# Last mixture-of-experts stage: row numbers in two halves, and each pair's rows written ahead of later transposes

## The edit

The row numbers are made in two halves of 16 experts each. The marks, the counting matmuls, the packing and the turning of the first half are done first; the weights are finished between packing and turning of the first half; the second half follows after the first half's row numbers are released. GpSimd waits for the first half ahead of its first eight gathers, and for the second half ahead of the gather of expert 16. A pair's transposes are now put behind gate and up and down of the pairs before it, on TensorE, and the copies and the vector work are reordered to match. The `xg` and `xgT` buffers no longer share memory with the router's buffers. One copy of the choice is dropped.

```diff
         assert scratch.at <= XN_ALL
-        scratch.restart()
         xg = scratch.take([P, XSLOTS, ROW3])
         xgT = scratch.take([P, 2, 2, C, P])
+        scratch.restart()
         hid3 = scratch.take([P, 2, 2, P])
...
-            pool.wait_ge(s_f3_dve, ROWS)
+            pool.wait_ge(s_f3_dve, ROWS_A)
             pool.wait_ge(s_stored, 16 * STORES)
             for e in range(XSLOTS):
                 gather(e)
             for e in range(E3):
                 scatter(e)
+                if e + XSLOTS == HALF3:
+                    pool.wait_ge(s_f3_dve, ROWS_B)
                 if e + XSLOTS < E3:
                     gather(e + XSLOTS)
...
-            pe.wait_ge(s_f3_dve, LOWS)
-            pe.wait_ge(s_f3_act, HIGHS_AT)
-            for h in range(2):
-                half = slice(h * HALF3, (h + 1) * HALF3)
+            def found(h):
+                pe.wait_ge(s_f3_dve, LOWS[h])
+                pe.wait_ge(s_f3_act, HIGHS_AT[h])
                 for t in range(NT):
-                    ins = pe.matmul(found_ps[h], is_high[:, t, half, :].rearrange("p e h -> p (e h)"),
-                                    is_low[:, t, half, :].rearrange("p e l -> p (e l)"), start=(t == 0), stop=(t == NT - 1))
+                    ins = pe.matmul(found_ps[h], is_high[:, t, half3(h), :].rearrange("p e h -> p (e h)"),
+                                    is_low[:, t, half3(h), :].rearrange("p e l -> p (e l)"), start=(t == 0), stop=(t == NT - 1))
                 ins.then_inc(s_f3_pe, 1)
-            pe.wait_ge(s_f3_dve, WIDE)
-            for h in range(2):
-                ins = pe.matmul(slot_ps[:, h * HALF3:(h + 1) * HALF3], wide_at[:, h, :, :].rearrange("p h l -> p (h l)"),
-                                of_block, start=True, stop=True)
-            ins.then_inc(s_f3_pe, 1)
+
+            def slots(h):
+                pe.wait_ge(s_f3_dve, WIDE[h])
+                pe.matmul(slot_ps[h], wide_at[:, h, :, :].rearrange("p h l -> p (h l)"), of_block,
+                          start=True, stop=True).then_inc(s_f3_pe, 1)
+
+            found(0)
+            slots(0)
+            found(1)
 
             def weights_ready(pe, i):
                 if 2 * i % GROUP3 == 0:
                     pe.wait_ge(s_expert[2 * i // GROUP3], 16 * (F3_W0 + 1))
 
-            pe.wait_ge(s_f3_dve, ROWS)
-            pairs_tensor(pe, FIRST3, TURNED3, GATHERED3, 0, PAIRS3, xg, xgT, hid3, None,
-                         lambda i, k: f3_w[:, 2 * i + k, :], weights_ready)
+            def turn_rows(i):
+                for e in (2 * i, 2 * i + 1):
+                    pe.wait_ge(s_xg[e % XSLOTS], 16 * (GATHERED3 + e // XSLOTS + 1))
+                pe.wait_ge(s_gT_out, TURNED3 + i - 1)
+                for k in range(2):
+                    for c in range(C):
+                        ins = pe.transpose(gT_ps[i % 2][:, k, c, :], xg[:, (2 * i + k) % XSLOTS, c * P:(c + 1) * P], ident[:, :])
+                ins.then_inc(s_gT, 1)
+
+            def gate_up(i):
+                weights_ready(pe, i)
+                pe.wait_ge(s_gT_out, TURNED3 + i + 1)
+                pe.wait_ge(s_hid3, FIRST3 + i - 1)
+                for k in range(2):
+                    for a in range(2):
+                        for c in range(C):
+                            at = (2 * c + a) * P
+                            ins = pe.matmul(gu3_ps[i % 2][:, k, a, :], f3_w[:, 2 * i + k, at:at + P], xgT[:, i % 2, k, c, :],
+                                            start=(c == 0), stop=(c == C - 1))
+                ins.then_inc(s_gu3, 1)
+
+            def down(i):
+                pe.wait_ge(s_hid3, FIRST3 + i + 1)
+                pe.wait_ge(s_y3, 2 * (FIRST3 + i - 1))
+                for k in range(2):
+                    ins = pe.matmul(dn3_ps[i % 2][:, k, :], hid3[:, i % 2, k, :], f3_w[:, 2 * i + k, 2 * D:3 * D],
+                                    start=True, stop=True)
+                ins.then_inc(s_dn3, 1)
+
+            turn_rows(0)
+            slots(1)
+            turn_rows(1)
+            pe.wait_ge(s_f3_dve, ROWS_B)
+            gate_up(0)
+            for i in range(PAIRS3):
+                if i + 1 < PAIRS3:
+                    gate_up(i + 1)
+                down(i)
+                if i + 2 < PAIRS3:
+                    turn_rows(i + 2)
...
+            turn_out(0)
+            turn_out(1)
+            tanh(0)
+            for i in range(PAIRS3):
+                if i + 1 < PAIRS3:
+                    tanh(i + 1)
+                if i + 2 < PAIRS3:
+                    turn_out(i + 2)
...
-            st.done(dve.tensor_tensor(c_rest, c_rest, c_biased, ALU.not_equal))
-            dve.tensor_copy(taken_b, c_rest[:, :, 0:E3]).then_inc(s_f3_dve, 1)
-            st.done(dve.tensor_copy(taken, c_rest[:, :, 0:E3]))
-            st.done(dve.tensor_tensor(c_rest, c_rest, c_prob, ALU.mult))
+            dve.tensor_tensor(taken_b, c_rest[:, :, 0:E3], c_biased[:, :, 0:E3], ALU.not_equal).then_inc(s_f3_dve, 1)
+            st.done(dve.tensor_tensor(c_taken, c_rest, c_biased, ALU.not_equal))
+            st.done(dve.tensor_tensor(c_rest, c_taken, c_prob, ALU.mult))
             st.done(dve.tensor_reduce(f3_sum[:, :, 0], c_rest, AX, ALU.add))
             st.done(dve.tensor_scalar(f3_sum, f3_sum, 1e-20, None, ALU.add))
             st.done(dve.reciprocal(f3_sum, f3_sum))
 
             dve.wait_ge(s_f3_pe, PLACES)
-            st.done(dve.tensor_tensor(flat(place), place_ps, flat(taken), ALU.mult))
+            st.done(dve.tensor_tensor(place, place_ps.rearrange("p (t e) -> p t e", t=NT), c_taken[:, :, 0:E3], ALU.mult))
             st.done(dve.tensor_scalar(flat(high), flat(place), 1.0 / LO3, -0.5 - 0.5 / LO3, ALU.mult, ALU.add))
             st.done(dve.tensor_scalar(flat(high), flat(high), ROUND, None, ALU.add))
             st.done(dve.tensor_scalar(flat(high), flat(high), ROUND, None, ALU.subtract))
-            dve.tensor_tensor(is_high, high.unsqueeze(3).to_broadcast([P, NT, E3, HI3]),
-                              highs.unsqueeze(1).unsqueeze(1).to_broadcast([P, NT, E3, HI3]), ALU.is_equal).then_inc(s_f3_dve, 1)
-            st.done(dve.scalar_tensor_tensor(out=flat(low), in0=flat(high), scalar=-float(LO3), in1=flat(place),
-                                             op0=ALU.mult, op1=ALU.add))
-            dve.tensor_tensor(is_low, low.unsqueeze(3).to_broadcast([P, NT, E3, LO3]),
-                              lows.unsqueeze(1).unsqueeze(1).to_broadcast([P, NT, E3, LO3]), ALU.is_equal).then_inc(s_f3_dve, 1)
-
+
+            def marks(h):
+                e = half3(h)
+                dve.tensor_tensor(is_high[:, :, e, :], high[:, :, e].unsqueeze(3).to_broadcast([P, NT, HALF3, HI3]),
+                                  highs.unsqueeze(1).unsqueeze(1).to_broadcast([P, NT, HALF3, HI3]), ALU.is_equal)\
+                   .then_inc(s_f3_dve, 1)
+                if h == 0:
+                    st.done(dve.scalar_tensor_tensor(out=flat(low), in0=flat(high), scalar=-float(LO3), in1=flat(place),
+                                                     op0=ALU.mult, op1=ALU.add))
+                dve.tensor_tensor(is_low[:, :, e, :], low[:, :, e].unsqueeze(3).to_broadcast([P, NT, HALF3, LO3]),
+                                  lows.unsqueeze(1).unsqueeze(1).to_broadcast([P, NT, HALF3, LO3]), ALU.is_equal)\
+                   .then_inc(s_f3_dve, 1)
+
+            def packed(h):
+                dve.wait_ge(s_f3_pe, FOUND[h])
+                st.done(dve.tensor_tensor(spread_at, found_ps[h].rearrange("p (e l) -> p e l", e=HALF3),
+                                          of_block.unsqueeze(2).to_broadcast([P, HALF3, LO3]), ALU.mult))
+                st.done(dve.tensor_reduce(packed_at[:, h, :], spread_at.rearrange("p e l -> p l e"), AX, ALU.add))
+                dve.tensor_tensor(wide_at[:, h, :, :], packed_at[:, h:h + 1, :].to_broadcast([P, HI3, LO3]),
+                                  of_high.unsqueeze(2).to_broadcast([P, HI3, LO3]), ALU.mult).then_inc(s_f3_dve, 1)
+
+            def rows_of(h):
+                dve.wait_ge(s_f3_pe, SLOTS[h])
+                dve.scalar_tensor_tensor(out=slot_row[:, half3(h)], in0=slot_ps[h], scalar=float(NT),
+                                         in1=found_in[:, 0, half3(h)], op0=ALU.mult, op1=ALU.add).then_inc(s_f3_dve, 1)
+
+            marks(0)
+            st.done(dve.tensor_scalar(not_yet.rearrange("p t e -> p (t e)"), upto_ps, slot_at, None, ALU.is_le))
+            st.done(dve.tensor_reduce(found_in[:, 0, :], not_yet.rearrange("p t e -> p e t"), AX, ALU.add))
+            st.done(dve.tensor_scalar(empty, found_in[:, 0, :], float(NT), spare_at, ALU.is_equal, ALU.mult))
+            st.done(dve.tensor_scalar(found_in[:, 0, :], found_in[:, 0, :], -float(NT), None, ALU.add))
+            st.done(dve.tensor_tensor(found_in[:, 0, :], found_in[:, 0, :], empty, ALU.add))
+            packed(0)
             st.done(dve.scalar_tensor_tensor(out=c_rest, in0=c_rest, scalar=1.5, in1=spread(f3_sum, EZ),
```

(69 more changed lines are left out.)

## What the kernel has to compute

```python
logits = xf.astype(jnp.float32) @ w_cls.T
scores = jax.nn.softmax(logits, axis=-1)
_, topk_idx = jax.lax.top_k(scores + bias[None, :], K)          # K = 8 of E + Z = 64
w = jnp.take_along_axis(scores, topk_idx, axis=-1)
w = w / (w.sum(-1, keepdims=True) + EPS) * SCALE
routed = topk_idx < E                                            # E = 32
...
buf = jnp.zeros((E, CAP, H), xf.dtype).at[ids_s, pos].set(x_exp[order], mode='drop')   # CAP = 128
gu = jnp.einsum('ech,ehf->ecf', buf, w_gate_up)
g, u = jnp.split(gu, 2, axis=-1)
act = jax.nn.silu(g) * u
y = jnp.einsum('eci,eih->ech', act, w_down)
...
out = routed_out * (1.0 + w_z.sum(-1, keepdims=True))
```

## Baseline

| what | value |
|---|---|
| three runs | 1054.94, 1050.04, 1041.43 us, median 1050.04 |
| profiled execution | 1042.37 us, span 1039.4 us, granted clock of TensorE 0.871 of full speed |
| first gather of the last layer issued | 904.74 us |
| first add of expert rows issued | 919.57 us |
| last gather, last add issued | 1001.90 us, 1020.83 us |
| store of the weights (128 KB), issue to landing | 2.5 us |
| store of the normalised rows (1024 KB), issue to landing | 4.8 us |
| DMA of an add, issue to landing | 3.5 to 4.2 us, median 3.8 |

### Profiler output for the unedited kernel

One profiled execution on the slowest core, in us unless ns is written; L12 is line 12 of the kernel. 1 busy time (PEld: TensorE's weight loads), 2 busy tenths in 40 slices (PEclk: granted clock), 3 DMA queues, 4 the chain that ended last, 5 costly groups with the idle time before them and its releaser, 6 DMA issues.

```text
span 1039.4 us, 15352 instructions
## 1 busy us (share of the span) xinstructions
PE 782.6 (75%) x5375; PEld 545.4 (52%) x5378; DVE 621.3 (60%) x1690; ACT 412.7 (40%) x983; POOL 313.4 (30%) x375
## 2 busy tenths in 40 slices
PE   7898799987999558777798999998964543265560
PEld 4675455566888457654455555554532322164550
DVE  3553766665887464345578797887847775722231
ACT  2441243331211112111868888888935432011110
POOL 2401000002332035526127053441132321167762
PEclk9998999999999779988889999999966655578885
DMA  8500000000000367963000000000048002035445
GB/s 317 158 1 1 0 1 1 1 1 1 1 2 10 136 208 257 270 201 100 8 1 12 2 2 12 2 2 2 2 182 360 0 1 81 20 74 84 78 69 147
DMA packets 30856, 72.86 MB, mean 70 GB/s; under 512 B 6806, under 2 KB 17751, under 8 KB 29404
## 3 DMA queue, kind: packets, MB, share of 16 engines
q1 hardware_dynamic: 22332, 56.67, 15.5%
q0 software_dynamic: 8448, 15.21, 7.6%
HBM read 57.69 MB, written 14.17 MB: 69 GB/s over the span
## 4 chain that ended last, share of the span: by engine, by line
PE 50%; DVE 20%; issue 9%; ACT 8%; DMA 6%; POOL 5%; SPq 1%; DVEq 0%; POOLq 0%; ACTq 0%
PE psum L1883 5%; PE psum L712 4%; PE psum L1384 3%; PE psum L1835 3%; PE psum L1901 3%; PE psum L1861 3%; PE psum L743 2%; PE psum L1121 2%; DMA ffn_region<-in_f_experts_dram 2%; ACT attn_region L1992 2%; DVE attn_region L2069 2%; PE psum L1061 2%; DMA l_sums<-ffn_region,scratch 1%; PE psum L362 1%; POOL scratch L2788 1%
## 5 line engine op out<-in xcount | busy, mean ns | idle before, releaser
L1992 ACT ACTIVATE attn_region<-attn_region 128x256 f32<-128x256 f32 x256 | 126.6, 500 | 5.8 <-DVE attn_region L2074 5.2
L2069 DVE CUSTOM_DVE_ANT_0 attn_region<-psum,attn_region 128x256 f32<-128x256 f32 x256 | 93.1, 420 | 36.1 <-PE psum L1861 32.2
L1883 PE MATMUL psum<-ident,attn_region 128*128 128x128 f32 x640 | 106.9, 291 | 10.0 <-ACT scratch L2005 8.7
L1883 PEld LDWEIGHTS psum<-ident,attn_region 128*128 128x128 f32 x640 | 69.2, 144 | 62.6 <-issue 46.4
L1434 DVE SCALAR_TENSOR_TENSOR scratch<-scratch,psum 128x256 f32<-128x256 f32 x36 | 15.2, 421 | 129.4 <-ACT scratch L1421 129.4
L201 POOL TENSOR_TENSOR ln_rstd<-ln_mv,minus_half 128x2 f32<-128x2 f32 x20 | 14.1, 706 | 234.6 <-DVE ln_mv L185 215.7
L2005 ACT ACTIVATE scratch<-psum 128x512 f32<-128x512 f32 x120 | 69.6, 588 | 21.2 <-PE psum L1883 21.1
L712 PE MATMUL psum<-ffn_region,xT 128*128 128x512 f32 x128 | 61.0, 614 | 0.0
L1783 POOL TENSOR_TENSOR scratch<-attn_region 128x512 f32<-128x512 f32 x16 | 20.4, 1274 | 131.3 <-ACT attn_region L1995 130.1
L2796 POOL DMA_INDIRECT l_sums<-ffn_region,scratch x32 | 50.6, 1580 | 26.1 <-DVE ffn_region L2921 18.8
L1901 PE MATMUL psum<-scratch,attn_region 128*32 128x128 f32 x1024 | 55.2, 288 | 0.9 <-ACT scratch L2011 0.9
(11 more groups left out here) (391 smaller groups left out, 1856.3 us busy)
## 6 DMA issues: line engine op xcount, KB each, us to landing
ffn_region<-in_f_experts_dram SPq DMA_DIRECT2D x33, 384.0 KB, 5.3
attn_region<-in_f_experts_dram SPq DMA_DIRECT2D x4, 3072.0 KB, 20.3
l_expert_rows<-prob SPq DMA_DIRECT2D x16, 256.0 KB, 4.7
ffn_region<-in_f_w_dram SPq DMA_DIRECT2D x1, 2048.0 KB, 11.9
attn_region<-in_l_wo_dram SPq DMA_DIRECT2D x1, 2048.0 KB, 20.5
attn_region<-in_l_w_dram SPq DMA_DIRECT2D x1, 1536.0 KB, 6.5
ffn_region<-in_f_gate_dram SPq DMA_DIRECT2D x1, 1408.0 KB, 6.0
attn_region<-in_l_w_dram SPq DMA_DIRECT2D x4, 256.0 KB, 5.5
```

Of the source, the lines that this page charges most:

```text
L1883: ins = pe.transpose(l2_pt_ps[n % 2][:, t * P:(t + 1) * P], probs[:, t, g * P:(g + 1) * P], ident[:, :])
L1992: ins = act.activation(ps, ps, ACT.Exp, bias=l2_neg[:, u % 2, r, g:g + 1], accum_out=l2_sum[:, j, h:h + 1])
L2069: st.mark(dve.tensor_tensor_reduce(out=l2_prob[:, u % 2, g, r * S:(r + 1) * S], in0=l2_sc[g][:, r * S:(r + 1) * S], in1=l2_mask[:, b % 2, ...
```

## On the chip

Run time went down by 1.0%.

The changed kernel takes 1036.43 us in the median of 20 runs (1029.12 to 1043.72), the kernel before 1049.38 us (1037.02 to 1055.01). The ratio is 0.9899, with a 95% interval of 0.9873 to 0.9926: 1.0% faster, clear of the noise.

What follows compares the result with a forecast made beforehand. The router's vector chain was taken to bound the last layer up to the first gather, then GpSimd's issue with short waits for rows. Savings stated as 3.1 + 0.5 + 9 = 12.5 us gave 1037 us, range 1026 to 1047.

Steps and rivals of the forecast that it cites:

- The loop's term: Last expert loop: GpSimd's six waits behind TensorE's wait at later transposes should go, about 9 us, leaving 3.2 us per expert.
- The halves: Last router: half the marks and one packing leave the path; row numbers some 5 us earlier, first gather 3.1 us earlier.
- the store of the weights: Before the first gather: issue moves only about 1.5 us ahead, 2.5 us to land, so the gather starts at about 901.6.
- The second half's row numbers: Last router: making them should fit under the eight first gathers.
- The first add: Start of the last expert loop: comes some 0.5 us earlier beyond the gain at the front.
- the last eight: End of the last expert loop: these adds, bound by landing, keep their 16 us.
- The other side: Last layer: VectorE stalls on earlier adds' landing, second-half vector work slows gathers: 1056 us; slower by over 2%: chance 0.02.
- The sum: Whole last layer: 3.1 + 0.5 + 9 = 12.5 us saved as stated, 1.2% off.

## Review

### Why the prediction was right

**The main cause.** For each pair of experts TensorE turns the gathered rows (transposes), multiplies them by two weight matrices (gate and up) and the result by a third (down); VectorE scales the rows, and GpSimd adds them in DRAM. The kernel became faster because the down matmuls of a pair of experts, whose rows GpSimd is about to add, no longer stand behind the transposes of the pair after next on TensorE, and so no longer wait for that pair's gather. The old order was transposes of pair i+2, gate and up of pair i+1, down of pair i. In the new one the transposes of pair i+2 come last. Gate and up of pair i+1 still stands ahead of down, but the last gather ahead of it is now that of one pair earlier, which GpSimd issues two experts sooner, an estimated 6.4 us at 3.19 us per expert. The stretch from the first to the 25th add fell from 85.40 to 76.60 us, 8.8 of the 10.96 us that the last layer lost. With only the loop order changed the kernel takes 76.58 us for the stretch and 0.9915 of the time of before (0.9862 to 0.9968). With only TensorE's order put back in the changed kernel it takes 83.72 us; with only ScalarE's and VectorE's orders put back it stays at 76.60 us.

**The loop's term.** The prediction took GpSimd's waits for result rows to come from TensorE's wait at the transposes of a later pair, with down queued behind them. It counted six such waits with about 9 us above the usual 0.3 us, and expected GpSimd's issue to be the only pace left, 3.2 us per expert. It measured 8.8 us and 3.19 us per expert. This step was right in size and in cause. The wait has what looks like a second factor, which the prediction did not name: behind idles of 4 to 6 us TensorE ran gate and up in 2.8 to 3.6 us instead of 1.95 us, right between the late gather and down. Its share was not separated: with 24 unused transposes put on TensorE to fill every second idle, in the old order, the stretch took 82.13 us, but the low clock only moved to the other pairs. In the changed kernel a gate and up at the low clock, 3.78 us, stands in the same place ahead of down and costs nothing, as the rows behind it were still ready 3.2 us before GpSimd came to add them.

**The halves.** The row numbers of the first 16 experts are now made ahead of the others. They were expected some 5 us earlier and came 5.35 us earlier. It was also foreseen that the store of the weights would hold the gather and leave only 3.1 us; 2.38 us were left. That term was mis-sized in two places: the store was issued 1.08 us earlier, not 1.5 us, counted from the router's first reduction (20.97 against 22.05 us), and the gather came 3.30 us behind the issue, of which the store's landing is only 2.5 us. By the prediction's own terms (the store issued at 900.14 us before, 1.5 us earlier now, 2.5 us to land) the gather would have started at 901.14 us; it said about 901.6 us and gave no reason for the 0.5 us between. In the changed kernel the store landed at 908.54 us and the gather started 0.77 us later; what takes that time is open. With VectorE's four instructions for the weights moved ahead of its marks (the comparisons that lead to the row numbers) the first gather came 2.15 us sooner still, although the row numbers came 0.8 us later, which shows that the store was the limit. The second half's row numbers did fit under the gathers: they are ready at 915.13 us, and the transposes that gate and up wait for anyway end at 917.2 us.

Even so the halves are a small part. With the halves alone, the loop order of before put back, the kernel took 0.9988 of the time of before (0.9947 to 1.003), and its trace is 1.30 us shorter from the router's first reduction to VectorE's last sum. On top of the new loop order they are worth 2.9 us (149.96 against 147.08 us, one trace each).

**The first add and the last eight.** The first add was expected 0.5 us nearer to the first gather and came 0.76 us nearer (14.07 against 14.83 us). That is partly luck, as the 0.76 us are the rest of two larger movements that the prediction did not separate. With the halves alone the first add came 0.92 us further from the gather (15.75 us), where the first pair's gate and up took 3.62 us against 2.86 us before; the new loop order on top of the halves took 1.68 us off, and on the kernel before only 0.38 us (14.45 us). The last adds were expected to keep their 16 us. They took 16.67 us from the 25th to the 32nd, 0.81 us more than before: a small miss. It comes with the loop order, which alone gives 16.61 us; why is open.

**The other side.** The strongest way to a slower kernel was that VectorE, which now scales a pair's rows ahead of making the next pair's hidden values, would stall on the landing of earlier adds. That stall is real: VectorE's scaling of rows waited for adds 8 times and 6.0 us in the changed kernel, against 2 times and 3.1 us before. GpSimd had slack enough behind it, so the stretch from the first to the 25th add did not feel it: with VectorE's and ScalarE's old orders it is 76.60 us as well. The vector work of the second half did not slow the gathers either, because the store held the first gather at 909.31 us until the marks of the second half were over at 909.4 us. With the weights made early two gathers fell beside these marks and took 1.5 us longer together.

**The sum.** 12.5 us were forecast; the terms 3.1, 0.5 and 9 us add up to 12.6. The ratio of 0.9899 gives 10.6 us of 1049.38 (7.8 to 13.3 us by its interval), the traces 10.96 us. By the traces the sum was 1.5 us too high: 0.7 us for the store, 0.8 us for the last adds, the other terms within 0.3 us.

### What to carry to other kernels

When one engine runs several stages of a pipeline in program order, put the stage whose result the bottleneck waits for ahead of the stage that waits for the longest transfer. Look for an idle that no compute explains on an engine off the critical path, and ask which short instruction of the critical chain is queued behind it: here TensorE was busy 65.2 of the 115 us from 905 to 1020 us, and still its order held GpSimd back by 8.8 us.

A result made earlier counts only up to the next thing that its user waits for. The row numbers came 5.35 us earlier and moved the gather by 2.38 us, since the weights' store was issued only 1.08 us earlier. List every wait of the consumer before shortening one.

For small changes in a long kernel, count stretches from an event shortly before the change. The spans of two traces differed by 4.0 us where the changed stage differed by 10.96 us.

### What the runs showed of the hardware

- TensorE's granted clock changes within the loop. In the kernel before, from the fifth pair on, the transposes behind an idle of 4.0 to 6.2 us ran at 0.50 of full speed and took 1.09 us; those behind 1.9 us or less ran at 1.00 and took 0.63 us. Behind idles of 2.1 to 2.3 us the kernels with the new order show both levels in what follows. Between 942.8 and 945.8 us of the kernel before, behind an idle of 4.61 us, the mean was 0.62 of full speed; between 948.9 and 950.8 us it was 1.00. These are the windows of the kernel after, for a gate and up of 3.78 us and one of 2.05 us; the columns are the stretch, busy time of each engine with its instructions, then the granted clock, DMA share and GB/s:

```profile
965.60:969.40 3.80, 3.77 (x17) 3.77 (x18) 0.00 (x0) 0.00 (x0) 3.19 (x3) 0.50 0.49 95
951.90:953.80 1.90, 1.90 (x17) 1.90 (x18) 0.00 (x0) 0.00 (x0) 1.59 (x1) 1.00 0.42 101
```

  The clock is 0.50 and 1.00 of full speed, the levels of 1.2 and 2.4 GHz, and the same 16 matmuls take 1.84 times as long at the lower one. The Trainium skill, "TensorE: Matmul & The Clock Gate", Part 1, describes a gate with these two rates that depends on how busy the array has been. These rows agree with the two rates, and the transposes behind long and short idles with the dependence.
- Indirect gathers that GpSimd issued while VectorE compared two float32 operands in on-chip memory took 1.83 and 1.74 us instead of 1.11 and 0.95 us. The Trainium skill, "SBUF — State Buffer", Who interferes with whom, says that a VectorE instruction with both inputs in that memory contends with a GpSimd instruction that reads it. The two rows agree with it, and with a gather reading its row numbers there. But a gather of the changed kernel, at 911.97 us, took its 0.95 us although such a VectorE instruction of 0.29 us fell into it, and no run here separates this cause from others.
- An issue of an indirect gather of 128 rows occupied GpSimd for 0.94 to 1.11 us (in the loop 0.99 us), an accumulating one for 1.55 to 1.63 us (median 1.59), with 0.30 us between two, and this did not change in any kernel apart from those two gathers.
